# Four graph layers on one core: late convolutions and the first attention units in one sequence of ticks

## The diff under test

`LATE` becomes 12, and the spacing of the convolutions in the last wave 4 ticks instead of 5, so that convolution 11 runs inside the recurrence too. The late ones, 12 to 15, begin at other offsets, with other PSUM banks, and load into the edge tiles `edges_of(g)` instead of one of the `conv` buffers. Value chunks of group 0 stand one a tick in ticks 75 to 82, and the keys and queries of group 1 in ticks 71 to 76. The mask values of group 0 go into the tile `first` and are made in tick 70. The unit loop becomes a function `heads_tick`, called at the end of every tick from `UNIT_0`, 82, on; the late convolutions occupy ticks up to 86. In ACT's and DVE's tick `scale_o` and `add_self` of late convolutions and `keep_V` move to the front. The rest of the diff moves buffers (`conv` gains four columns).

```diff
-LATE = 11
-LAST_TICK = C_TICKS + 7
-UNIT_TICKS = range(-1, UNITS + HEADS)
+LATE = 12
+UNIT_0 = C_TICKS + 2
+LAST_TICK = UNIT_0 + UNITS + HEADS
+VALUES_0 = C_TICKS - 5
...
-            at = WAVE_TICKS * (k // WAVE) + WAVE_TICKS + 2 + 5 * (k % WAVE) + offset
+            at, o = WAVE_TICKS * (k // WAVE) + WAVE_TICKS + 2 + (5 if k < 2 * WAVE else 4) * (k % WAVE), offset
         else:
-            at = C_TICKS - 3 + (k - LATE) + late
-        if at == t:
+            at, o = C_TICKS - 2 + (k - LATE), late
+        if o is not None and at + o == t:
...
-            return 5 - g % 2 if g else 6
+            return 5 - g % 2 if g > 1 else 7
...
-            return (6, 7, 6) if g < LATE else (2, 3, g % 2)
+            return (6, 7, 6) if g < LATE else (5, 2, 3)
...
+                if t == 66:
+                    load_adj3(0)
                 if t == 70:
                     sp.wait_ge(e_c, 2)
                     place_rows(0)
-                if t == C_TICKS - 1:
-                    for g in range(2):
-                        load_adj3(g)
+                if t == 76:
+                    place_rows(1)
...
+                if t == 70:
+                    mask_values(0)
+                if t >= UNIT_0:
+                    heads_tick(t - UNIT_0)
...
-                k = conv_at(t, -2, 3)
+                k = conv_at(t, -2, None)
                 if k is not None:
                     add_self(k)
...
+                if 0 < t - VALUES_0 <= HEADS:
+                    keep_V(0, t - VALUES_0 - 1)
+                k = conv_at(t, None, 4)
+                if k is not None:
+                    scale_o(k)
                 if step_at(t - 3):
                     high_g(t - 3)
...
-                if g == 0 and c < 2:
-                    claim(7 - c, e_Vk, c + 1)
+                if g == 0 or g == 1 and c < 2:
+                    claim(7 - c % 2, e_Vk, g * HEADS + c + 1)
...
-                k = conv_at(t, 4, 4)
+                k = conv_at(t, 4, 3)
                 if k is not None:
                     conv_project(k)
...
-                k = conv_at(t, -3, 3)
+                k = conv_at(t, -3, 1)
                 if k is not None:
                     conv_transposes(k)
-                k = conv_at(t, 2, 3)
+                k = conv_at(t, 2, 2)
                 if k is not None:
                     conv_aggregate(k)
-                if t == 65:
-                    transpose_he(0)
-                if t == 67:
-                    keys_and_queries(0)
-                if C_TICKS <= t < C_TICKS + 4:
-                    for c in range(2):
-                        values(0, 2 * (t - C_TICKS) + c)
+                if t in (65, 71):
+                    transpose_he((65, 71).index(t))
+                if t in (67, 73):
+                    keys_and_queries((67, 73).index(t))
+                if 0 <= t - VALUES_0 < HEADS:
+                    values(0, t - VALUES_0)
+                if t >= UNIT_0:
+                    heads_tick(t - UNIT_0)
```

More of the change, by code:

```diff
@@ L495, in add_b2, with shift, normalize, mask_values @@
                 pool.tensor_tensor(d_ts, d_ts, bcast(b2row[:, :]), ALU.add).then_inc(d_t1, 1)
+            def shift(u):
+                pool.wait_ge(u_Y, u + 1)
+                pool.tensor_tensor(X_of(u), X_of(u), along(max_of(u)), ALU.subtract).then_inc(u_Z, 1)
+            def normalize(u):
+                h = u % HEADS
+                pool.wait_ge(u_r, u + 1)
+                back(pool, u_T, u - 3)
+                pool.tensor_tensor(P_u[u % 4], E_u[u % 4], along(sm(h, 3)), ALU.mult).then_inc(u_P, 1)
+            def mask_values(g):
+                b = g % 2
+                pool.wait_ge(e_ld[b], (g // 2 + 1) * 16)
+                back(pool, u_X, (g - 1) * HEADS)
+                pool.tensor_scalar(M_s(g), adj_s(g), -1.0, -NEG, ALU.add, ALU.mult).then_inc(e_M, 1)
+            def heads_tick(t):
+                g, h = divmod(t, HEADS)
+                if 0 <= t - 1 < UNITS:
+                    shift(t - 1)
+                if 0 <= t - 3 < UNITS:
+                    normalize(t - 3)
+                if h == 2 and 0 <= g < NG - 3:
+                    ln_pow(ln_e, g + 3)
+                if h == 6 and g + 1 < NG:
+                    mask_values(g + 1)
             for t in range(FIRST_TICK, LAST_TICK):
@@ L1103, in high_kq, with heads_tick @@
                 act.activation(kq_hi[b], ps[0:KQ, kq_bank(g)], ACT.Identity, bias=ckq[0:KQ, 0:1]).then_inc(e_kqhi, 1)
+            def heads_tick(t):
+                g, h = divmod(t, HEADS)
+                if 0 <= t - 1 < UNITS:
+                    leaky(t - 1)
+                if 0 <= t - 5 < UNITS:
+                    keep_A(t - 5)
+                if chunk_of(t - 1):
+                    keep_V(*chunk_of(t - 1))
+                if h == 7 and g < NG - 2:
+                    high_hT(g + 2)
+                if h == 3 and 1 <= g < NG - 1:
+                    high_kq(g + 1)
+                if 0 <= t - 2 < UNITS:
+                    exponent(t - 2)
+                if h == 5 and 0 <= g < NG - 3:
+                    heads_apply(g + 3, (0, 1))
+                if h == 6 and 0 <= g < NG - 3:
+                    heads_apply(g + 3, (2, 3))
+                if h == 6 and 0 <= g - 1 < NG:
+                    tanh(g - 1)
             for t in range(FIRST_TICK, LAST_TICK):
@@ L1436, in keys_and_queries, with heads_tick @@
                 pe.matmul(ps[:, bank], Wkq2[:, 0], split[:, b, 1], start=False, stop=True).then_inc(e_kq, 1)
+            def heads_tick(t):
+                g, h = divmod(t, HEADS)
+                if 0 <= t < UNITS:
+                    logits(t)
+                if h == 3 and 1 <= g < NG - 1:
+                    keys_and_queries(g + 1)
+                if 0 <= t - 5 < UNITS:
+                    probs_T(t - 5)
+                if 0 <= t - 6 < UNITS:
+                    attend(t - 6)
+                if chunk_of(t):
+                    values(*chunk_of(t))
+                if h == 7 and g < NG - 2:
+                    transpose_he(g + 2)
             for t in range(FIRST_TICK, LAST_TICK):
```

167 lines of the change are left out of this document (62 added, 105 removed).

## The program it belongs to

```python
h = jnp.maximum(_layernorm(x, axis=-1), 0.0)
x = x + _L1_gnn_ref(...)   # five steps: m = h @ weight[l]; agg = A.T m; h = GRU(agg, h)
...
x = x + _L2_gnn_ref(...)   # relu(d * (adj + I) * d @ X @ W.T + b), d = rowsum ** -0.5
...
# heads: feat = X @ fc_w + fc_b by head, q and k one number per node and head
logits = q + jnp.swapaxes(k, -1, -2)
masked = leaky_relu(logits + (1.0 - adj) * NEG, 0.01)
out = sigmoid(softmax(masked) @ feat @ fp_w + fp_b + X)
```

## Baseline

| | |
|---|---|
| time, median of 3 runs | 1036.15 us (1034.68 to 1036.66) |
| profiled execution, its own time | 1040.88 us |
| its span on the core | 1039.1 us |
| PE busy | 926.2 us, 89% |
| ACT busy | 763.8 us, 74% |
| DVE busy | 762.8 us, 73% |
| POOL busy | 611.3 us, 59% |

### One profiled run, no edit

How to read it: one execution, slowest core, us unless ns; L and a number is a source line. 1 busy time by engine, 2 the same in 40 slices (tenths; PEclk the granted TensorE clock), 3 DMA queues, 4 the chain that set the end, 5 groups by cost and what they waited for, 6 DMA issues and landing times.

```text
span 1039.1 us, 18457 instructions
## 1 busy us (share of the span) xinstructions
PE 926.2 (89%) x5433; PEld 781.1 (75%) x5433; DVE 762.8 (73%) x2716; ACT 763.8 (74%) x1525; POOL 611.3 (59%) x560
## 2 busy tenths in 40 slices
PE   4759999999999899999889995569999999999997
PEld 3647888878888778887768884448777777777887
DVE  3553788778877877887687666167888877888885
ACT  2355888868888678887566664368889898888996
POOL 2142554555555646555445443168888788888896
PEclk9677999999999999999999997679999999999999
DMA  6000000111011001000000001001000001000000
GB/s 173 21 1 21 21 2 21 32 31 32 1 31 31 14 18 32 21 11 1 11 11 14 2 21 41 1 13 34 24 24 25 25 24 45 24 24 25 26 25 21
DMA packets 48136, 25.34 MB, mean 24 GB/s; under 512 B 2851, under 2 KB 47606, under 8 KB 48038
## 3 DMA queue, kind: packets, MB, share of 16 engines
q1 hardware_dynamic: 46768, 23.44, 7.9%
q10 hardware_dynamic: 1078, 0.53, 0.2%
q0 software_dynamic: 192, 0.20, 0.1%
HBM read 18.92 MB, written 4.19 MB: 22 GB/s over the span
## 4 chain that ended last, share of the span: by engine, by line
PE 31%; POOL 26%; DVE 18%; issue 14%; ACT 8%; DMA 1%; SPq 0%; POOLq 0%; DVEq 0%; ACTq 0%
POOL gates L533 10%; POOL conv L526 6%; PE ps L1283 5%; PE ps L1285 5%; PE ps L1284 5%; POOL first L526 4%; POOL gates L490 3%; PE ps L1330 3%; DVE gates L735 3%; ACT first L919 2%; DVE splits L712 2%; PE ps L1359 2%; PE ps L1276 2%; ACT gates L1024 1%; PE ps L1319 1%
## 5 line engine op out<-in xcount | busy, mean ns | idle before, releaser
L487 POOL TENSOR_TENSOR gates<-h_state,gates 128x512 f32<-128x512 f32 x80 | 103.4, 1293 | 247.0 <-ACT gates L1024 247.0
L1283 PE MATMUL ps<-splits,gru_w 128*128 128x512 f32 x480 | 199.2, 415 | 0.3
L1285 PE MATMUL ps<-splits,gru_w 128*128 128x512 f32 x480 | 191.3, 399 | 0.0
L1284 PE MATMUL ps<-splits,gru_w 128*128 128x512 f32 x480 | 191.2, 398 | 0.0
L533 POOL TENSOR_TENSOR gates<-h_state,small 128x512 f32<-128x512 f32 x128 | 134.4, 1050 | 10.9 <-DVE small L781 10.9
L776 DVE TENSOR_REDUCE small<-h_state 128x4 f32<-128x512 f32 x128 | 86.9, 679 | 43.5 <-ACT h_state L1067 43.0
L490 POOL TENSOR_TENSOR gates<-gates 128x512 f32<-128x512 f32 x80 | 108.0, 1351 | 15.0 <-ACT gates L1027 9.7
L1285 PEld LDWEIGHTS ps<-splits,gru_w 128*128 128x128 f32 x480 | 91.4, 190 | 22.4
L1283 PEld LDWEIGHTS ps<-splits,gru_w 128*128 128x128 f32 x480 | 91.5, 191 | 19.4 <-ACT gates L1027 1.1
L1284 PEld LDWEIGHTS ps<-splits,gru_w 128*128 128x128 f32 x480 | 91.9, 191 | 18.7
L1024 ACT ACTIVATE gates<-gates,gate_b 128x512 f32<-128x512 f32 x80 | 57.4, 717 | 56.7 <-DVE gates L738 55.2
(11 more groups left out here) (217 smaller groups left out, 2468.5 us busy)
## 6 DMA issues: line engine op xcount, KB each, us to landing
gates<-in_adj SPq DMA_DIRECT2D x20, 256.0 KB, 2.9
x_all<-in_x SPq DMA_DIRECT2D x16, 256.0 KB, 3.5
out_x<-x_all SPq DMA_DIRECT2D x16, 256.0 KB, 2.6
conv<-in_adj SPq DMA_DIRECT2D x13, 256.0 KB, 3.3
first<-in_adj SPq DMA_DIRECT2D x12, 256.0 KB, 2.9
splits<-splits SPq DMA_DIRECT2D x128, 4.0 KB
edges<-in_adj SPq DMA_DIRECT2D x3, 256.0 KB, 2.8
he_first<-in_L_gnn_fp_w ACTq DMA_DIRECT2D x1, 512.0 KB, 8.2
```

Of the source, the lines that this page charges most:

```text
L487: pool.tensor_tensor(flat(diff[:, b]), h_of(g), flat(cand_n[:, b]), ALU.subtract).then_inc(c_d, 1)
L1283: pe.matmul(ps[:, bank], hi, hi_s, start=start, stop=False)
L1284: pe.matmul(ps[:, bank], lo, hi_s, start=False, stop=False)
L1285: return pe.matmul(ps[:, bank], hi, lo_s, start=False, stop=stop)
```

## On the chip

The edit saved 1.6% of the run time.

The changed kernel takes 1019.13 us (median of 4 runs, 1015.67 to 1020.42) beside 1035.41 for the kernel before: a ratio of 0.9837, with a 95% interval of 0.9809 to 0.9866. Measured again, beside the first experiments, it took 1016.1 us (5 runs) beside 1036.69, a ratio of 0.9794 (0.9775 to 0.9814). The forecast was 1017.8, in the range 1012 to 1027.5, and faster; the time fell in it.

What follows compares the result with a forecast made beforehand. PE paces the recurrence; behind it a chain of waits leaves a hole before `shift` of unit 2. State 79 at 637.5 plus 35.9 gives 673.4 against 691.80; 18.4 off the median 1036.15 gives 1017.8 us, range 1012 to 1027.5.

Steps and rivals of the forecast that it cites:

- state 79: Last state of the recurrence, forecast finished at 637.5 us where it stood at 633.34, 4.2 us late.
- `shift` of unit 2: POOL instruction ending the hole behind the recurrence, forecast at 673.4 us against 691.80, 18.4 us earlier.
- The first part: Work moved into the recurrence: tanh of tick 79 5.0 us later, 0.8 credited, last state at 637.5 us.
- PE's additions: Transposes, aggregate, keys, queries and value chunks joining PE's queue ahead of tick 78, 5.96 us.
- The stall and the projection in tick 78: On PE behind tick 78's products: projection of convolution 11 1.05 us, then a 1.12 us wait for `scale_o`.
- the second part: Chain of late convolutions and first units from the last state to `shift` of unit 2, 35.9 us.
- The chain in the hole of before: Behind the old recurrence: POOL waits 35.0 us for `scale_o`, DVE 16.5 for POOL, 10.3 us a convolution.
- the third rival: Late convolution rounds don't overlap and stay at 10.3 us: gain only 7 us, 1029 us; chance 0.08.
- the sum: Total along convolutions and first units: `shift` of unit 2 18.4 us earlier, remaining 347.30 us unchanged, giving 1017.8 us.
- The rule on the shared port: Four `relu_add` on DVE beside POOL's first shifts may lock each other out, up to 2.8 us; left out.
- the slower clock: Rival: lower PE clock behind the recurrence and a longer stall, gain 9.6 us, 1026.5 us; chance 0.23.
- The rhythm of the units: Fourth rival: unit groups, 22.24 us each, settle worse; at 1.6 us a group 1042 us; chance 0.04.

Runs made afterwards that it cites:

- no_overlap: Changed kernel with the units begun at tick 87 instead of 82, behind the four late convolutions; 1015.7 us, ratio 0.9797 to the kernel before.
- values_two: Changed kernel with the value products of group 0 back to two a tick in ticks 80 to 83; 1020.7 us, ratio 0.9825 to the kernel before.
- all_back: old_steps with convolution 11 moved back to just before the last state and values two a tick; 1036.4 us, ratio 0.9992 to the kernel before.
- old_steps: no_overlap with the steps of convolutions 12 to 15 put back into their old ticks and places; 1021.4 us, ratio 0.9857 to the kernel before.
- scale_late: Changed kernel with late `scale_o` behind copy and apply on ScalarE, late projections in two alternating PSUM banks; 1011.1 us, ratio 0.9757 to the kernel before.
- both_orders: scale_late plus `relu_add` ahead of `mask_max`, `keep_V` behind `scale_o` from tick 80, convolution 11's projection in bank 7; 1010.8 us, ratio 0.9745.

## Afterwards

### Why the prediction was right, and where it was off

From the mark the saving was 19.1 us in the first trace and 16.7 in the second, and 16.3 and 20.6 in the medians of the two measurements; 18.4 had been forecast. That the time came within 1.3 us of the likeliest is in part luck: the two measurements of the changed kernel differ by 3.0 us, and its two traces by 2.4 from the mark. The steps say more. The first five count from the mark in tick 63 (for the products of ticks 78 and 79: 617.47 and 622.13 us before, 618.08 and 625.45 after, each less its mark):

| step | forecast | trace after |
|---|---|---|
| products of tick 66, wait for `add_self` gone | 0.8 earlier | 1.15 earlier |
| products of tick 78 | 5.9 later | 4.0 later |
| products of tick 79 | 8.5 later | 6.7 later |
| tanh of tick 79 | 5.0 later | 3.5 later |
| state 79 | 4.2 later | 3.5 later |
| aggregate of convolution 14, from state 79 | 14.8 | 15.0 |
| logits of unit 0 ended | 17.9 | 17.2 |
| `scale_o` of 13 and of 14 ended | 21.0, 29.4 | 20.4, 29.3 |
| `shift` of unit 2 | 35.9 | 36.4 (38.8 in the second trace) |
| from there to the end | 347.3 | 346.7 |

The 14.8 of the forecast is 0.1 above its own terms (8.1 + 6.6), which changes nothing here. The first part was sized a little too high. The term is PE's additions, 5.96 us up to tick 78: with the 1.15 us of the wait that went, the row gives 4.0 + 1.15 = 5.1. The stall and the projection in tick 78 were put at 8.5 - 5.9 = 2.6 and gave 6.7 - 4.0 = 2.7; the stall itself is 0.89.

The chain of the second part held, to 0.8 us at each place of the first trace, and the chain that ended last there runs through the instructions that the prediction names. That DVE's order binds the convolutions to the units was shown: without the binding the aggregates stand 5.8, 5.6 and 5.6 us apart (no_overlap) instead of 5.8, 6.8 and 7.5, and the kernel in which it is opened at both places is 5.3 us faster in the medians.

Three readings did not hold as they stand. The chain in the hole of before was read from POOL's 35.0 us for `scale_o` and DVE's 16.5 us for POOL. In the rounds neither is on the chain that ended last: it goes from the aggregate through apply, `scale_o` and `keep_V` on ACT to the value chunks, projection and transposes on PE and over `add_self` to the next aggregate; bias and `relu_add` join it only behind the last aggregate. PE's wait for `keep_V`, 13.0 us in three rounds, was not named. Against the third rival it was said that a round is shorter because it holds one value chunk instead of two and no projection. By values_two the second chunk alone costs between nothing and 4.6 us in the new ticks; it costs much only with the late steps in their old ticks and places (all_back, 3.81 us of one wait). And the sum let all of the gain run through a chain with the units in it, without asking what it would be without them: it would be the same (no_overlap).

The rule on the shared port was left out of the sum with a price of up to 2.8 us. One of the four `relu_add` met POOL's `shift`, and took 1.51 us instead of 0.69, so 0.8 us, behind the mark of unit 2:

```profile
669.99 1.51 DVE L781 SCALAR_TENSOR_TENSOR x_all<-conv,x_all 128x512 f32<-128x512 f32 x1 [0.99 <-POOL conv L512]
```

Of the rivals, the slower clock came at most in part. From state 79 to `shift` of unit 2 it was 0.73 before, and 0.71 and 0.60 after; the 0.76 of the prediction is that of a shorter stretch. The trace at 0.60 is 2.4 us longer from the mark than that at 0.71, not 4 and more. The rhythm of the units stayed, 22.2 us from `shift` of unit 8 to that of unit 16 in both kernels. The rounds did not stay at 10.3 us.

### What to carry to other kernels

Where several engines work in order on one chain, ask of every step not how long it takes but what stands ahead of it in its engine's tick. Here the new ticks of the late steps, and their new places within a tick, made room for the other parts: on the old ones convolution 11 and the values cost 15.0 us more together, on the new ones nothing and at most 4.6, and the overlap paid nothing by itself. Of these two, the runs speak for the tick between producer and consumer and not for the front of the tick: old_steps took both back at once, but scale_late and both_orders have `scale_o` at the end of ScalarE's tick again, one tick later than old_steps, and both_orders `keep_V` too, and they are among the fastest. An overlap of two chains in one in-order queue gains only what the first chain doesn't lose: take it away once before believing in it. And count traces from a mark behind the start, since here the executions differ by more ahead of it than some of the parts are worth.

### What was not expected of the hardware

The time ahead of the work differs much between executions: POOL's first `h_minus_n` began between 86.62 us (values_two) and 93.55 us (old_steps), 7 us apart, in kernels whose instructions up to there are the same. Why was not tried, nor how much of the spread of the runs it makes.

The meeting of `relu_add` and `shift` costs the same each time. In both_orders three of the four `relu_add` took 1.51 us, each begun 0.07 or 0.08 us behind POOL's `shift` (DVE first, then POOL):

```profile
650.65 1.51 DVE L781 SCALAR_TENSOR_TENSOR x_all<-conv,x_all 128x512 f32<-128x512 f32 x1 [3.53 <-POOL conv L512]
654.77 1.51 DVE L781 SCALAR_TENSOR_TENSOR x_all<-conv,x_all 128x512 f32<-128x512 f32 x1
658.89 1.51 DVE L781 SCALAR_TENSOR_TENSOR x_all<-conv,x_all 128x512 f32<-128x512 f32 x1 [1.77 <-POOL conv L512]
```

```profile
650.57 1.04 POOL L517 TENSOR_TENSOR first<-first 128x512 f32<-128x512 f32 x1
...
654.70 1.04 POOL L517 TENSOR_TENSOR first<-first 128x512 f32<-128x512 f32 x1
...
658.82 1.04 POOL L517 TENSOR_TENSOR conv<-conv 128x512 f32<-128x512 f32 x1
```

In no_overlap none of them did, since none began while a `shift` ran. That a VectorE instruction with two SBUF inputs contends with a GpSimd instruction that reads SBUF is what the Trainium skill (SBUF — State Buffer, Who interferes with whom) states. The traces agree, with 1.51 - 0.69 = 0.82 us a meeting, where 0.96 us of the `shift` were left. A POOL instruction on four columns shows no such cost: in the kernel before, a `relu_add` that began at 649.20, 0.07 us behind a 1.02 us POOL instruction (L466, 128x4), took 0.69 us.
